# Value matmuls of attention in two blocks of two key chunks, in place of four blocks of one

### What does this kernel compute?

```python
x = L0_attn_x                       # 8 x 512 x 128, float32
xn = _layernorm(x, axis=-1)
# attention, 16 heads of 8 columns
v_r = jnp.einsum('bhnd,sd->bhns', v, rope)
scores = jax.nn.softmax(jnp.einsum('bhnd,bhmd->bhnm', q, k) / jnp.sqrt(jnp.float32(hd)), axis=-1)
out = jnp.einsum('bhnm,bhms->bhns', scores, v_r)
out = jnp.einsum('bhnt,ts->bhns', out, rope)
out = out.transpose(0, 2, 1, 3).reshape(B, T, D)
attn = out @ Wo + bo
# ffn: token group g (512 tokens) has its own two matrices
h1 = jnp.einsum('gmh,goh->gmo', xg, W1) + b1[:, None, :]
h2 = jnp.einsum('gmo,gho->gmh', h1, W2) + b2[:, None, :]
return x + attn + h2
```

### What does the change do?

At heads 1 and 3 of a step TensorE now runs two chunks of the values back to back; at heads 0 and 2 it runs none. The copies of the next batch's values, which ScalarE makes once the old ones have been read, move from heads 0, 1, 2 of the first group and head 0 of the second to heads 1, 2, 3 of the first and head 0 of the second. Before the even chunk of the second group's step TensorE waits for the copies of both chunks. Neither the instructions of the values nor their number change, and the last group's step (`last_step`) keeps its order.

```diff
-V_COPIES = [(0, 0), (0, 1), (0, 2), (1, 0)]
+V_COPIES = [(0, 1), (0, 2), (0, 3), (1, 0)]
@@ step of the tensor block
                     if (i, 0) in jobs:
                         jobs[i, 0]()
-                    if do_pv:
+                    if do_pv and i % 2:
                         if s == 1:
                             pe.wait_ge(v_copied, 4 * b + (i + 1))
+                        pv_chunk(G - 1, (s - 1) % NG, i - 1)
                         pv_chunk(G - 1, (s - 1) % NG, i)
                     if (i, 1) in jobs:
                         jobs[i, 1]()
```

### What did one profiled run look like?

One profiled execution on the slowest core, in us unless ns is written; L12 is line 12 of the kernel. 1 busy time (PEld: TensorE's weight loads), 2 busy tenths in 40 slices (PEclk: granted clock), 3 DMA queues, 4 the chain that ended last, 5 costly groups with the idle time before them and its releaser, 6 DMA issues.

```text
span 470.3 us, 8997 instructions
## 1 busy us (share of the span) xinstructions
PE 437.6 (93%) x2464; PEld 168.0 (36%) x2507; DVE 360.9 (77%) x666; ACT 326.8 (69%) x671; POOL 128.7 (27%) x234
## 2 busy tenths in 40 slices
PE   5578999999999999999994999999999999999996
PEld 3343333334333333334331333433433343422322
DVE  4799989977888788877883668887788878888602
ACT  4304876786768867787773687778777886778783
POOL 5225721253023421163020341206211351200010
PEclk8769999999999999999998799999999999999999
DMA  5677441255324553346234054243622554230101
GB/s 177 189 225 188 180 128 48 64 158 174 85 84 109 208 135 85 83 146 186 83 81 107 31 184 129 83 126 120 184 73 75 141 196 112 81 81 7 29 24 47
DMA packets 54052, 54.62 MB, mean 116 GB/s; under 512 B 7136, under 2 KB 46464, under 8 KB 54000
## 3 DMA queue, kind: packets, MB, share of 16 engines
q1 hardware_dynamic: 54000, 54.00, 39.7%
HBM read 30.33 MB, written 23.27 MB: 114 GB/s over the span
## 4 chain that ended last, share of the span: by engine, by line
PE 83%; DVE 9%; issue 4%; ACT 3%; DMA 1%; POOL 0%; DVEq 0%; ACTq 0%; POOLq 0%
PE ps_u L297 25%; PE ps_m L281 23%; PE ps_e L287 22%; DVE negmax L659 4%; PE ps_side L239 4%; PE ps_side L236 3%; ACT probs L535 2%; PE ps_side L253 1%; PE ps_side L227 1%; DVE stats L638 1%; DVE xn L759 1%; DVE xn L651 1%; PE ps_m L306 1%; DMA x_all<-in_x 1%; PE ps_m L236 0%
## 5 line engine op out<-in xcount | busy, mean ns | idle before, releaser
L659 DVE TENSOR_REDUCE negmax<-ps_m 128x1 f32<-128x512 f32 x512 | 317.4, 682 | 69.2 <-PE ps_m L281 69.1
L535 ACT ACTIVATE probs<-ps_e 128x512 f32<-128x512 f32 x512 | 270.6, 602 | 69.4 <-PE ps_e L287 54.4
L281 PE MATMUL ps_m<-k_stack,q_stack 96*128 96x512 bf16 x512 | 197.1, 387 | 17.2 <-DMA k_stack<-k_scratch 5.9
L287 PE MATMUL ps_e<-q_stack,k_stack 128*128 128x512 bf16 x469 | 178.0, 383 | 4.1 <-issue 2.5
L297 PE MATMUL ps_u<-probs,v_ones 128*32 128x512 f32 x992 | 133.6, 611 | 0.1
L287 PEld LDWEIGHTS ps_e<-q_stack,k_stack 128*128 128x128 bf16 x512 | 49.3, 98 | 163.6 <-ACT probs L535 86.5
L281 PEld LDWEIGHTS ps_m<-k_stack,q_stack 96*128 96x128 bf16 x512 | 50.2, 98 | 62.1 <-DVE negmax L659 25.5
L824 POOL TENSOR_TENSOR max_parts<-negmax,zero 128x16 bf16<-128x16 f32 x32 | 7.0, 220 | 195.5 <-DVE negmax L659 195.5
L531 ACT ACTIVATE u_sb<-ps_u 128x512 f32<-128x512 f32 x31 | 18.5, 597 | 26.0 <-PE ps_u L297 26.0
L297 PEld LDWEIGHTS ps_u<-probs,v_ones 128*32 128x32 f32 x992 | 19.6, 108 | 43.6 <-issue 29.5
L813 POOL TENSOR_TENSOR parts<-qk_f,parts 128x512 bf16<-128x512 f32 x14 | 16.2, 1154 | 27.7 <-ACT parts L506 27.7
(11 more groups left out here) (110 smaller groups left out, 269.9 us busy)
## 6 DMA issues: line engine op xcount, KB each, us to landing
q_stack<-q_scratch SPq DMA_DIRECT2D x32, 288.0 KB
k_stack<-k_scratch SPq DMA_DIRECT2D x32, 288.0 KB
q_scratch<-parts SPq DMA_DIRECT2D x21, 384.0 KB, 3.5
k_scratch<-parts SPq DMA_DIRECT2D x21, 384.0 KB, 3.0
w_sb<-in_w SPq DMA_DIRECT2D x16, 256.0 KB, 5.0
u_scratch<-u_sb SPq DMA_DIRECT2D x112, 18.0 KB
heads<-u_scratch SPq DMA_DIRECT2D x7, 256.0 KB, 4.4
rden_all<-r_scratch SPq DMA_DIRECT2D x7, 256.0 KB, 3.2
```

Source lines behind the costliest of these rows:

```text
L281: nc.tensor.matmul(ps_m[:, tile_bank(r, tile), :], q_stack[0:MAX_ROW, g, i, c * P:(c + 1) * P], k_stack[0:MAX_ROW, g, i, :], start=True, s ...
L287: nc.tensor.matmul(ps_e[:, tile_bank(r, tile), :], k_stack[:, g, i, c * P:(c + 1) * P], q_stack[:, g, i, :], start=True, stop=True).then_i ...
L535: nc.scalar.activation(probs[:, s % 2, i, c, :], ps_e[:, tile_bank(r, tile), :], ACT.Exp, scale=float(HD) ** -0.5).then_inc(e_done, 1)
L659: nc.vector.tensor_reduce(negmax[:, g % 2, C * i + c:C * i + c + 1], ps_m[:, tile_bank(r, tile), :], AX_X, ALU.max, negate=True).then_inc( ...
```

### How fast was the old version?

| what | value |
|---|---|
| median of 3 runs | 471.69 us (471.45 to 472.21) |
| the profiled execution's span | 470.3 us |
| TensorE matmuls busy | 437.6 us (93%) |
| VectorE busy | 360.9 us (77%) |
| ScalarE busy | 326.8 us (69%) |
| GpSimd busy | 128.7 us (27%) |
| chain that ended last | PE 83%, DVE 9%, issue 4%, ACT 3%, DMA 1% |
| granted clock, 60 to 460 us | 1.00 in eight stretches of 40 us, 0.93 and 0.94 in the two from 220 to 300 us |

### Faster or slower?

The changed kernel takes 490.52 us (490.12 to 492.78, four runs) against 471.95 us (471.45 to 472.95) for the kernel before on the same chip: 1.04 times as long, 95% interval 1.0373 to 1.0427, or 18.6 us more. TensorE's mean granted clock was 0.970 in the profiled execution before and 0.975 in the one after, so the clock is not the cause.

The account below looks back on a forecast made before the run. The prediction took VectorE's maxima, through the ring of three ps_m banks, to pace the kernel: 48 pairs x 0.62 us = 30 us, less 5 us of VectorE side work, about 25 us slower, so 497 us, range 485 to 508 us.

Parts of the forecast that it names:

- 48 pairs of heads at 0.62 us each: Pairs of heads in the thirty changed groups, less about 12 with an even-head side job: 30 us lost.
- 12 at nothing: About 12 of 60 pairs, two for each of six middle batches, with an even-head side job: no net loss.
- 5 us off: Taken off the 30 us because VectorE's normalisation and evacuations fill some of the new idle time.
- VectorE's maxima pace the kernel before: Ring of three ps_m banks: VectorE's 512 reductions, 0.62 us each, pace TensorE, which runs only three tiles ahead.
- an m tile that seemed to wait for its bank: Fourth m tile of the stretch read: said to wait for its bank and start at 289.93, value block following at 290.24.
- the gap that I read: VectorE between 291.52 and 291.90, after a value block: said to have run dry, 0.38 us for each block.
- The case against the forecast: Side jobs and evacuations let TensorE set the pace; 60 fewer block switches save 0.09 us each: 466 us; chance of faster 0.05.
- 0.62 us more for each pair: At the value blocks: one double block idles VectorE 1.38 us, where two single blocks idled it 0.76 us.
- Side jobs at an even head gain back what they lose: In about 12 pairs, a side job once added to a value block now stands alone, covered by the banks: no net loss.
- VectorE's own side work fills some of the new idle time: Normalisation and evacuations on VectorE run in the idle time at double blocks: 5 us taken off the loss.
- ScalarE should follow: ScalarE is faster per tile than VectorE, so it adds no loss of its own; no size given.

### Why was the prediction right in its direction and wrong in its account?

**The cause.** Most of the 18.6 us is lost because two value blocks put together leave a longer burst of tiles between blocks: TensorE outruns VectorE there and has to wait for a free bank. Four tiles of each kind between two blocks became eight. TensorE fills a PSUM bank with an m tile each 0.44 us, and VectorE, which takes the tile's row maxima, frees one each 0.60 us. A ring of three banks hides that over four tiles but not over eight: the last four m tiles of a burst of the changed kernel start 0.60 us apart (366.35, 366.95, 367.55, 368.15), and the eight span 3.56 us. With both readers of the rings made light (VectorE's maxima and ScalarE's exponentials each of half a tile) they span 3.06 us, and the same doubling makes the kernel 4.4 us faster (462.9 against 467.4 us). With the maxima alone halved the doubling costs 4.3 us (476.2 against 471.9), with nothing halved 18.6 us. So the readers' pace costs an estimated 18.6 + 4.4 = 23 us, and the shorter stream of TensorE gives a part back. A wait of TensorE for GpSimd, told below, is a second cause: 3.2 us.

**The direction and the time.** 497 us was predicted, with 485 to 508, and 490.5 us came: 18.6 us of loss where 25 were forecast. The way was right for a reason that held only after the change, and that the sum came near was in part luck: errors in its terms cancelled. The forecast had 48 pairs of heads at 0.62 us each, 12 at nothing, and 5 us off. Measured, the six pairs with the w2T and w12 jobs, which the forecast put at nothing, lost 3.8 us, the six with VectorE's normalisation 3.9 us, and the 47 others only 9.8 us.

**"VectorE's maxima pace the kernel before" was wrong.** I read it from VectorE's waits for TensorE and from an m tile that seemed to wait for its bank. But that tile, at 289.93, was in step: it starts 0.43 us after the one ahead of it, at 289.50. The m tiles of a plain burst of the kernel before start 0.44 us apart to the last:

```profile
352.17 1.07 PE L297 MATMUL ps_u<-probs,v_ones 128*32 128x512 f32 x8
353.17 0.39 PE L287 MATMUL ps_e<-q_stack,k_stack 128*128 128x512 bf16 x1
353.39 0.38 PE L281 MATMUL ps_m<-k_stack,q_stack 96*128 96x512 bf16 x1
...
353.83 0.38 PE L281 MATMUL ps_m<-k_stack,q_stack 96*128 96x512 bf16 x1
...
354.27 0.38 PE L281 MATMUL ps_m<-k_stack,q_stack 96*128 96x512 bf16 x1
...
354.71 0.38 PE L281 MATMUL ps_m<-k_stack,q_stack 96*128 96x512 bf16 x1
355.02 1.06 PE L297 MATMUL ps_u<-probs,v_ones 128*32 128x512 f32 x8
```

At 289.93 only the weight load waited, by 0.19 us ahead of a matmul that was not late. Nor was VectorE idle in all of the gap that I read, 291.52 to 291.90. It was at work on something else, between the two lines that I read:

```profile
291.44 0.54 DVE L666 RECIPROCAL rden<-den 128x64 f32<-128x64 f32 x1
```

With the maxima halved the kernel before took 471.9 us, no less, and its plain pairs of heads stayed at 5.69 to 5.75 us. TensorE paced it. The case against the forecast had said so (466 us, faster), but missed that VectorE takes over with the change.

The Trainium skill ("TensorE: Matmul & The Clock Gate", Back-to-back issue gap) gives N/2.4 + 2.5 ns at the full clock for an isolated gap between matmuls, 216 ns for 512 columns, and about 131 ns for a sustained stream of weight loads and matmuls of that size. These traces agree with the first figure and not with the second: bursts of m and e tiles, each with its weight load, ran at 0.22 us a tile and never below 0.21, also with both readers made light. The measurement decides: 0.22 us a tile was TensorE's own speed here.

**"0.62 us more for each pair" was mis-sized.** Plain pairs lost 0.21 to 0.27 us, where 0.62 was forecast. The time that VectorE makes no reductions at a single block is 0.47 us and not 0.38: reductions start 0.60 us apart, not 2.48 / 4 = 0.62, and in the pair read they restart 1.06 to 1.09 us after the last start, less 0.60. So two single blocks left VectorE dry for 0.95 us and not 0.76. The double block leaves it dry for 1.17 us (5.96 - 8 x 0.60 = 1.16 by the rounded numbers of the plain pair) and not 1.38, since its second chunk adds 0.85 us and not 1.0, and since TensorE, now held by the ring, starts the last m tile as soon as its bank is free, so that VectorE has more left to do when the block begins: it starts its last reduction 1.06 us after that m tile (369.21 and 368.15), where before it was 0.91 us (290.84 and 289.93). In a plain pair of 5.69 us the two single blocks leave it dry for 0.89 us (5.69 - 8 x 0.60), so there the loss is 0.27 us. Seen from TensorE, in such a pair, the double block takes 1.85 us (368.47 to the next tile at 370.32) in place of two of 1.00 us, and one switch into a block is saved, 0.09 us (0.31 us from the last m tile at 354.71 to the block at 355.02, against 0.22 us from tile to tile): 0.24 us gained, as with both readers light (5.45 against 5.69 us). The burst loses 3.56 - 3.06 = 0.50 us. The net is 0.26 us, and 0.27 was measured.

**"Side jobs at an even head gain back what they lose" held for one of two.** Twelve pairs with a side job at the even head were put at nothing. The six with the output job got 0.08 us shorter. The six with the w2T and w12 jobs got 0.64 us longer. Between these two jobs GpSimd multiplies and adds for the bias, and the value block of head 2 used to give it time. With that block gone TensorE waits 0.55 us for it. With the w12 job put behind the double block the kernel took 487.3 us in place of 490.5, and four of the six pairs 7.29 us. This was missed altogether.

**"VectorE's own side work fills some of the new idle time" had the wrong sign for the largest piece.** The normalisation (1.11 us, at the start of a batch) used to run under the value block of head 0. That block is gone from there, and the ring fills while VectorE normalises. These are lines of PE, PEld and DVE there, in the kernel before and then in the changed one:

```profile
312.06 1.06 PE L297 MATMUL ps_u<-probs,v_ones 128*32 128x512 f32 x8
312.06 1.11 DVE L651 TENSOR_SCALAR xn<-x_all,mv,rstd 128x128 f32 x4
...
313.82 0.10 PEld L281 LDWEIGHTS ps_m<-k_stack,q_stack 96*128 96x128 bf16 x1 [0.44 <-DVE negmax L659]
```

```profile
323.69 1.11 DVE L652 TENSOR_SCALAR xn<-x_all,mv,rstd 128x128 f32 x4
...
325.45 0.39 PE L281 MATMUL ps_m<-k_stack,q_stack 96*128 96x512 bf16 x1 [0.97 <-DVE negmax L660]
```

Five of these six pairs lost 0.85 us each; the sixth, at the loop's turn, got 0.36 us shorter. With the maxima halved in both kernels the difference is 0.29 us in three of the six, so VectorE's load is most of it. With the exponentials halved as well, an m tile of the double blocks still waited 0.42 us behind the normalisation:

```profile
142.21 0.39 PE L281 MATMUL ps_m<-k_stack,q_stack 96*128 96x512 bf16 x1 [0.42 <-DVE negmax L663]
```

No run moved the normalisation by itself.

**"ScalarE should follow" was nearly right.** It is no limit in either real kernel's plain pairs, but it is the next one. With the maxima halved most plain pairs of double blocks still took 5.65 to 5.73 us, and with the exponentials halved too 5.45 us. No run made ScalarE alone light.

### What carries over to other kernels?

Where one engine fills a ring and a slower one empties it, and the filler has other work to put between, spread that work evenly. What counts is the number of tiles between two blocks: a ring of three hid readers at 0.60 us behind a writer at 0.44 us for four tiles in a row, and not for eight. No run here changed the number of banks. Read who sets the pace from the spacing of the starts on the busy engine: a wait in front of a weight load costs nothing while the matmuls behind it keep their spacing, and a reader that runs dry at each block is not yet the limit. Before blocks are merged, list what ran under the block that goes away (here a normalisation and GpSimd's chain to a side job).

The Trainium skill ("Perfetto Trace Analysis", Optimization Strategy) takes the same gap repeating on the engine that should be saturated as a sign that there may not be enough buffers for the next tile. The plain bursts of the changed kernel fit that, with 0.60 us in place of 0.44 us between their last m tiles, each waiting for a free bank; whether a larger ring would cure it, no run here shows.

### What did the runs show of the hardware?

Sixteen value matmuls in a row (four column groups, two chunks) hold TensorE for 1.85 us, eight for 1.00 us: the second chunk costs 0.85 us, and 0.15 us goes once per block. Thirty-two in a row held it for 3.57 us, which is 0.15 + 4 x 0.855. The value matmuls were busy for 133.6 us in blocks of one chunk, 119.7 us in blocks of two and 113.5 us in blocks of four. What doubling saves on TensorE's own stream, 0.24 us for each pair of heads, became time only where the readers of the rings kept up.
